# Eight slots instead of four for the tokens and weights of routed tiles, read at the head of VectorE's step

## The chip, the cores and the metric

The kernel runs on one core of one Trainium2 chip. The metric is device time in microseconds (us) of one execution. Three executions of the kernel before took 715.96, 717.88 and 718.94 us, median 717.88.

## The reference, cut to what matters

A transformer block over 2 sequences of 2048 tokens with 256 features: causal linear attention, then a mixture of 8 experts of which each token uses the best two. The changed part is the second half:

```python
xn = rms_norm(layernorm(x), norm_scale)
scores_topk, idx = top_k(xn @ w_router.T, 2)
weights = softmax(scores_topk)
for each of a token's two experts e:
    u, gate = split(xn @ w_up[e].T)          # 256 -> 2 x 512
    out += weights * ((u * silu(gate)) @ w_down[e].T)   # 512 -> 256
x = x + out
```

## The kernel before

Attention and routing come first (to about 350 us). They write each token's normalised row twice, once per chosen expert, into `routed_rows` in HBM, sorted by expert. A row has 260 numbers: 256 features, then the token's number (`TOKEN`), two numbers for its weight (`W_SECOND`, `W_GAP`) and its first expert (`FIRST_EXPERT`).

The routed stage takes these rows in 71 tiles of 128. The first 56 go as 28 pairs (both tiles of one expert), the last 15 as singles. Each engine runs its own `pair_step(t)` and `single_step(t)`; `over_routed` gives every engine the same sequence of steps, with pairs 4 to 23 in a loop of four steps, the others written out. The order on an engine is the order of the code, and engines wait for each other only by semaphores. Step t of a pair:

- **SP** loads a pair's 2 x 128 rows into `xr` (in the trace `rot_parts`), which holds four tiles. `load_pair(t)` waits until `row_weights` of pair t-2 has read the slots.
- **PE** (TensorE): `pair_up(t)` first half, the transposes of pair t+1 out of `xr` (in the trace L1758), `pair_up(t)` second half (24 matmuls a half, L1774), then `pair_down(t-1)` (24 matmuls, L1740).
- **ACT** (ScalarE): silu of the gate (L734), splitting rows and hidden values into a high half (L748, L740).
- **DVE** (VectorE): `pair_hidden` (product of up and gate, L1287, into `hid`, in the trace `attn`), low halves (L1280, L1292), `row_weights` (three small instructions for each tile, L1266 to L1270: they read the four last numbers of a row out of `xr` and leave the token in `token_of` and the weight in `w_row`), and `weigh` (L1275: down product times `w_row` into `y`, in the trace `attn`).
- **POOL** (GpSimd): `add_rows` (L1455), an indirect DMA that adds the 128 rows of `y` onto `out` at the rows that `token_of` names. Two tiles can hold the same token, so the adds of a pair start only when those of the pair before have landed:

```python
for i in range(2):
    pool.wait_ge(added[i], 16 * (t - 1))
```

`token_of` and `w_row` have RING = 4 slots, so pair t writes the slots of pair t-2, and must wait until the adds of pair t-2 have landed. That is the wait `dve.wait_ge(added[u % 2], 16 * landed)` in `row_weights`, with landed = t - 1. PE's `pair_down(t)` for tile i waits for the `weigh` of that tile of pair t-1 (`y_ready`), whose PSUM bank it writes.

A single does the same with 12 + 12 matmuls for up (L1720), transposes of its hidden values (L1483) and 12 matmuls for down. Its adds wait for those of the tile before.

Of the kernel before, what the change touches and what calls it, by code (L numbers as in the profile page):

```python
# [18 lines left out]
RING = 4  # L19
XRING = 8  # L20
PIECE = 512
HALF = P // 2
# [30 lines left out]
def block_kernel(nc, x, x_t, w_qk, w_v, w_o, w_o_rows, norm_scale_col, rope, norm_scale, w_router, w_up, w_down, consts_f, consts_b,  # L53
# [11 lines left out]
    assert experts == 8 and hidden == 512  # L65
    assert paired <= HALF and singles <= HALF and paired % RING == 0
    table_width = HALF + singles
# [3 lines left out]
    with ExitStack() as ctx:  # L71
# [143 lines left out]
        is_first = sb("is_first", [P, 2])  # L215
        w_row = sb("w_row", [P, RING, 1])
        token_of = sb("token_of", [P, RING, 1], U32)

# [209 lines left out]
        def over_routed(eng, pair_step, single_step):  # L428

            body = 4  # L430
            whole = (pairs - 1) // body
            for t in range(-1, body):
                pair_step(t, t % 2)
            with eng.Fori(1, whole) as group:
                for k in range(body):
                    pair_step(group * body + k, k % 2)
            for t in range(whole * body, pairs):
                pair_step(t, t % 2)
            single_step(-1, RING - 1)
            pair_step(pairs, pairs % 2)  # L440
            for t in range(singles + 1):
                single_step(t, t % RING)

# [101 lines left out]
        def _(act):  # L545
# [196 lines left out]

            def pair_step(t, b):
                if alive_pair(t):
                    pair_gate(t, b, 0)
                if alive_pair(t + 1):
                    act.wait_ge(pair_xrT_psum, t + 2)
                    nc.scalar.activation(pair_xT_high[:, 1 - b, :, :], ps_xrT[:, :], ACT.Copy,  # L748
                                         scale=X_SCALE).then_inc(pair_xT_high_ready, 1)
                if alive_pair(t):  # L750
                    pair_hidden_high(t, b, 0)
                    pair_gate(t, b, 1)
                    pair_hidden_high(t, b, 1)

            def single_step(t, u):
# [21 lines left out]
        def _(dve):  # L777
# [480 lines left out]

            def row_weights(at0, n, u, landed):
# [8 lines left out]
                nc.vector.tensor_copy(token_of[:, u, :], xr[:, u, TOKEN:TOKEN + 1].bitcast(U32)).then_inc(w_step, 1)  # L1268
                dve.wait_ge(w_step, 3 * n + 2)
                nc.vector.scalar_tensor_tensor(w_row[:, u, :], is_first[:, u % 2:u % 2 + 1], xr[:, u, W_GAP:W_GAP + 1],  # L1270
                                               xr[:, u, W_SECOND:W_SECOND + 1], ALU.mult, ALU.add).then_inc(w_step, 1)

            def weigh(n, u):
                dve.wait_ge(w_step, 3 * n + 3)
                nc.vector.tensor_scalar(y[:, u, :], ps_down[u % 2][:, 0:dim], w_row[:, u, :], y_unscale[:, :],  # L1275
                                        ALU.mult, ALU.mult).then_inc(y_ready, 1)
# [18 lines left out]

            def pair_step(t, b):
                if alive_pair(t):
                    pair_hidden(t, b, 0)
                if alive_pair(t + 1):
                    pair_rows_low(t + 1, 1 - b)  # L1300
                if alive_pair(t):
                    pair_hidden_low(t, b, 0)
                    dve.wait_ge(pair_loaded[b], 8 * (t - b) + 16)
                    for i in range(2):
                        row_weights(2 * t + i, 2 * t + i, 2 * b + i, t - 1)
                    pair_hidden(t, b, 1)
                    pair_hidden_low(t, b, 1)
                if alive_pair(t - 1):
                    for i in range(2):
                        dve.wait_ge(pair_down_psum, 2 * (t - 1) + i + 1)  # L1310
                        weigh(2 * (t - 1) + i, 2 * (1 - b) + i)

            def single_step(t, u):
                if alive_single(t + 1):
# [15 lines left out]
        def _(pool):  # L1330
# [120 lines left out]

            def add_rows(n, u):
                pool.wait_ge(y_ready, n + 1)
                settle(pool)
                pool.indirect_dma_start(  # L1455
                    out=out[:, :], out_offset=bass.IndirectOffsetOnAxis(ap=token_of[:, u, :], axis=0),
                    in_=y[:, u, :], in_offset=None, compute_op=ALU.add).then_inc(added[u % 2], 16)

            def pair_step(t, b):
                if alive_pair(t - 1):  # L1460
# [3 lines left out]
                    for i in range(2):  # L1464

                        add_rows(2 * (t - 1) + i, 2 * (1 - b) + i)

            def single_step(t, u):
                if alive_single(t - 1):
                    pool.wait_ge(added[0], 16 * (pairs + t // 2))  # L1470
                    pool.wait_ge(added[1], 16 * (pairs + (t - 1) // 2))
                    add_rows(paired + t - 1, (u + 3) % RING)

# [6 lines left out]
        def _(pe):  # L1480
# [310 lines left out]

            def pair_step(t, b):
                e = expert_of(2 * t) if alive_pair(t) else None
# [8 lines left out]

            def single_step(t, u):
                e = expert_of(single_column(t)) if alive_single(t) else None
# [74 lines left out]
```

## Time and profile before

| | before |
|---|---|
| profiled execution, its own time | 716.17 us |
| its span | 714.0 us |
| median of 3 runs | 717.88 us (715.96 to 718.94) |
| PE busy | 623.5 us, 87% of the span |
| DVE busy | 465.9 us, 65% |
| ACT busy | 371.6 us, 52% |
| POOL busy | 332.7 us, 47% |
| granted TensorE clock, 380 to 600 us | 1.00 of full speed |
| PE busy, each 40 us from 380 to 580 us | 35.6 to 37.6 us |

Busy shares of the span are averages over stages. The routed stage fills the second half: pairs from about 356 to 630 us, singles after that. In its windows PE is busy for about nine tenths, VectorE for a little over a half.

### The profile page before, as it was taken

The numbers are of one execution on the slowest core, as the hardware profiler recorded it, in microseconds if no ns is written. First come the engines' busy times: TensorE is split into PE (matmuls) and PEld (weight loads), VectorE is DVE, ScalarE is ACT, GpSimd is POOL, SyncE is SP. The second block draws the span as 40 slices with busy tenths as digits, with TensorE's granted clock in tenths as the row PEclk, the third lists the DMA queues.
The fourth block names the chain that finished last, engine by engine and source line by source line (L and its number), as shares of the span: only waits on it lengthen the run. The fifth ranks groups of instructions, "written<-read, shape, count | busy, mean of one in ns | idle before, by whom it ended". The sixth has DMA issues, their size and how long they took to land.

```text
span 714.0 us, 17509 instructions
## 1 busy us (share of the span) xinstructions
PE 623.5 (87%) x5204; PEld 457.9 (64%) x5205; DVE 465.9 (65%) x1434; ACT 371.6 (52%) x777; POOL 332.7 (47%) x331
## 2 busy tenths in 40 slices
PE   5999999999889898988189999899899989789992
PEld 3666666666656565655168777777777778656661
DVE  4766667888999999995445555555555555455651
ACT  1699887788877877775233333233333323223330
POOL 2544666767668766765403332233333233343332
PEclk9999999999999999999689999999999999999997
DMA  6755522212222122011403333333333333333321
GB/s 210 303 187 179 205 75 75 75 47 74 69 76 90 57 73 68 31 39 61 149 16 62 56 58 53 59 54 49 59 54 57 53 60 59 55 54 59 60 39 22
DMA packets 42835, 56.79 MB, mean 80 GB/s; under 512 B 5489, under 2 KB 38129, under 8 KB 41745
## 3 DMA queue, kind: packets, MB, share of 16 engines
q0 software_dynamic: 13344, 17.97, 14.7%
q1 hardware_dynamic: 24880, 23.51, 11.8%
q10 hardware_dynamic: 4544, 14.48, 5.6%
q8 instruction: 36, 0.59, 0.3%
q14 instruction: 31, 0.25, 0.1%
HBM read 32.59 MB, written 23.35 MB: 78 GB/s over the span
## 4 chain that ended last, share of the span: by engine, by line
DMA 20%; issue 15%; DVE 13%; PE 9%; ACT 4%; POOL 4%; DVEq 1%; ACTq 1%; POOLq 0%; SPq 0%
DMA out<-attn,token_of 19%; DVE attn L1287 3%; POOL out L1455 2%; ACT phi L740 2%; PE bank L1720 2%; DVE attn L1275 2%; PE bank L1740 2%; PE bank L1774 1%; POOL routed_rows L1408 1%; PE bank L1488 1%; DMA rot_parts<-routed_rows 1%; DVE rows L985 1%; PE bank L1483 1%; PE bank L1585 1%; PE bank L1562 1%
## 5 line engine op out<-in xcount | busy, mean ns | idle before, releaser
L1455 POOL DMA_INDIRECT out<-attn,token_of x71 | 110.7, 1559 | 247.5 <-DVE attn L1275 201.4
L1774 PE MATMUL bank<-v_pad,up_sb 128*128 128x256 f16 x1344 | 158.1, 275 | 1.6 <-DVE v_pad L1280 1.5
L1774 PEld LDWEIGHTS bank<-v_pad,up_sb 128*128 x1344 | 132.0, 99 | 19.2 <-issue 2.9
L740 ACT ACTIVATE phi<-attn 128x512 f16<-128x512 f32 x56 | 35.0, 626 | 106.4 <-DVE attn L1287 106.4
L673 ACT ACTIVATE attn<-bank 128x512 f32<-128x512 f32 x128 | 66.1, 603 | 38.0 <-PE bank L1562 38.0
L1740 PE MATMUL bank<-down_sb,phi 128*128 x448 | 80.0, 279 | 4.4 <-DVE attn L1275 4.4
L1408 POOL DMA_INDIRECT routed_rows<-rows,slot_of x64 | 71.2, 1113 | 17.2 <-issue 15.3
L1488 PE MATMUL bank<-wqk_sb,xT 128*128 128x512 f32 x128 | 63.1, 616 | 2.0 <-DVE rot_parts L871 1.4
L1740 PE MATMUL bank<-down_small,xT 128*128 x224 | 62.1, 277 | 0.0
L1344 POOL TENSOR_TENSOR rot<-rot_parts 128x512 f32<-128x512 f32 x32 | 40.5, 1267 | 32.7 <-DVE rot_parts L871 31.4
L1740 PEld LDWEIGHTS bank<-down_sb,phi 128*128 128x128 f16 x448 | 43.8, 98 | 16.3 <-issue 5.2
L1292 DVE SCALAR_TENSOR_TENSOR xT<-phi,attn 128x512 f16<-128x512 f16 x56 | 38.5, 687 | 20.2 <-ACT phi L740 20.2
L1266 DVE TENSOR_TENSOR is_first<-rot_parts,state 128x1 f32<-128x1 f32 x71 | 11.2, 158 | 60.1 <-DMA out<-attn,token_of 56.6
L748 ACT ACTIVATE v_pad<-bank 128x512 f16<-128x512 f32 x28 | 16.7, 597 | 61.0 <-PE bank L1758 61.0
L1287 DVE SCALAR_TENSOR_TENSOR attn<-bank,hid_scale,q_work 128x512 f32<-128x512 f32 x56 | 41.9, 748 | 9.9 <-PE bank L1774 9.8
L734 ACT ACTIVATE q_work<-bank,unscale 128x512 f32<-128x512 f32 x56 | 38.4, 686 | 18.7 <-PE bank L1774 17.9
L1361 POOL TENSOR_TENSOR kacc<-kacc,phi 128x256 f32<-128x256 f32 x30 | 21.9, 731 | 52.7 <-PE bank L1586 52.7
L1280 DVE SCALAR_TENSOR_TENSOR v_pad<-bank,v_pad 128x512 f16<-128x512 f32 x28 | 19.4, 691 | 40.2 <-ACT v_pad L748 40.2
L1275 DVE TENSOR_SCALAR attn<-bank,w_row,y_unscale 128x256 f32<-128x256 f32 x71 | 36.1, 539 | 13.3 <-PE bank L1740 13.2
L1488 PE MATMUL bank<-wv_sb,xT 128*128 128x264 f32 x128 | 35.4, 400 | 9.8 <-DVE rank_prod L995 9.8
L1562 PE MATMUL bank<-q_work,kT 32*128 32x256 f32 x512 | 36.7, 400 | 7.6 <-ACT q_work L658 7.5
L1488 PEld LDWEIGHTS bank<-wv_sb,xT 128*128 128x128 f32 x128 | 24.1, 194 | 29.4 <-issue 27.2
(187 smaller groups left out, 1337.2 us busy)
## 6 DMA issues: line engine op xcount, KB each, us to landing
up_sb<-w_up ACTq DMA_DIRECT2D x8, 1024.0 KB, 5.2
rot_parts<-routed_rows SPq DMA_DIRECT2D x28, 260.0 KB, 2.8
xin<-x SPq DMA_DIRECT2D x32, 128.0 KB, 2.3
xT<-x_t SPq DMA_DIRECT2D x32, 128.0 KB, 3.1
down_sb<-w_down ACTq DMA_DIRECT2D x8, 512.0 KB, 6.9
out<-acc SPq DMA_DIRECT2D x32, 128.0 KB, 2.3
rot_parts<-routed_rows SPq DMA_DIRECT2D x15, 130.0 KB, 2.2
out<-attn,token_of POOLq DMA_INDIRECT x71, 3.8
```

What stands on the lines that cost most here:

```text
L673: nc.scalar.activation(attn[:, g, :, :], ps_scores[g][:, :], ACT.Relu).then_inc(attn_cut, 1)
L740: nc.scalar.activation(pair_hT_high[:, b, h, :, :], hid[:, h, :], ACT.Copy, scale=1 / LOW_SHIFT).then_inc(pair_hT_high_ready, 1)
L1275: nc.vector.tensor_scalar(y[:, u, :], ps_down[u % 2][:, 0:dim], w_row[:, u, :], y_unscale[:, :], ALU.mult, ALU.mult).then_inc(y_ready, 1)
L1287: nc.vector.scalar_tensor_tensor(hid[:, h, :], bank[2 * h + 1][:, :], hid_scale[:, :], sgate, ALU.mult, ALU.mult).then_inc(pair_hid_ready, 1)
L1292: nc.vector.scalar_tensor_tensor(pair_hT_low[:, b, h, :, :], pair_hT_high[:, b, h, :, :], -LOW_SHIFT, hid[:, h, :].rearrange("p (c t) -> p ...
L1344: nc.gpsimd.tensor_tensor(rot[:, :], rot_a[:, :], rot_b[:, :], ALU.add).then_inc(rot_ready, 1)
L1408: pool.indirect_dma_start(out=routed_rows[:, :], out_offset=bass.IndirectOffsetOnAxis(ap=slot_of[:, u, k:k + 1], axis=0), in_=rows[:, u, : ...
L1455: pool.indirect_dma_start(out=out[:, :], out_offset=bass.IndirectOffsetOnAxis(ap=token_of[:, u, :], axis=0), in_=y[:, u, :], in_offset=Non ...
L1488: last = nc.tensor.matmul(dst, lhs(c), rhs(c), start=c == 0, stop=c == chunks - 1)
L1562: last = nc.tensor.matmul(ps_scores[g][:, c * dim:(c + 1) * dim], kT[rows32, c, :], q_pair[rows32, c, :, :], start=False, stop=True, skip_ ...
L1740: last = nc.tensor.matmul(dst, hidden_T, w, start=c == 0 and k == 0, stop=c == HC - 1 and k == 2)
L1774: last = nc.tensor.matmul(dst[:, q * 2 * P:(q + 1) * 2 * P], w[:, part * PIECE + n0:part * PIECE + n0 + P], rows_T[:, b, c, :], start=c == ...
```

## The change

`token_of` and `w_row` get eight slots (WRING), and each step passes a number that counts to four pairs (`q`) or eight tiles (`w`) beside the old one. `row_weights` of pair t now waits for the adds of pair t-4, and stands at the head of VectorE's step, ahead of `pair_hidden(t, b, 0)`. `weigh`, which writes a `y` slot that still rotates over four tiles, gets a wait of its own for the adds of the slot's last user (pair t-3 for the `weigh` of pair t-1). The order of the singles stays, with the same changed waits. No instruction of SP, PE, ACT or POOL changes place.

```diff
+WRING = 8
-        w_row = sb("w_row", [P, RING, 1])
-        token_of = sb("token_of", [P, RING, 1], U32)
+        w_row = sb("w_row", [P, WRING, 1])
+        token_of = sb("token_of", [P, WRING, 1], U32)
...
-            def weigh(n, u):
+            def weigh(n, u, w, landed):
                 dve.wait_ge(w_step, 3 * n + 3)
-                nc.vector.tensor_scalar(y[:, u, :], ps_down[u % 2][:, 0:dim], w_row[:, u, :], y_unscale[:, :],
+                if not (isinstance(landed, int) and landed < 1):
+                    dve.wait_ge(added[u % 2], 16 * landed)
+                nc.vector.tensor_scalar(y[:, u, :], ps_down[u % 2][:, 0:dim], w_row[:, w, :], y_unscale[:, :],
                                         ALU.mult, ALU.mult).then_inc(y_ready, 1)
...
-            def pair_step(t, b):
+            def pair_step(t, q):
+                b = q % 2
                 if alive_pair(t):
+                    dve.wait_ge(pair_loaded[b], 8 * (t - b) + 16)
+                    for i in range(2):
+                        row_weights(2 * t + i, 2 * t + i, 2 * b + i, 2 * q + i, t - 3)
                     pair_hidden(t, b, 0)
                 if alive_pair(t + 1):
                     pair_rows_low(t + 1, 1 - b)
                 if alive_pair(t):
                     pair_hidden_low(t, b, 0)
-                    dve.wait_ge(pair_loaded[b], 8 * (t - b) + 16)
-                    for i in range(2):
-                        row_weights(2 * t + i, 2 * t + i, 2 * b + i, t - 1)
                     pair_hidden(t, b, 1)
                     pair_hidden_low(t, b, 1)
                 if alive_pair(t - 1):
                     for i in range(2):
                         dve.wait_ge(pair_down_psum, 2 * (t - 1) + i + 1)
-                        weigh(2 * (t - 1) + i, 2 * (1 - b) + i)
+                        weigh(2 * (t - 1) + i, 2 * (1 - b) + i, 2 * ((q + 3) % 4) + i, t - 2)
...
                     dve.wait_ge(rows_loaded[u], 4 * (t - u) + 16)
-                    row_weights(single_column(t), paired + t, u, pairs + t // 2 - 1)
+                    row_weights(single_column(t), paired + t, u, w, pairs + t // 2 - 3)
                     hidden_product(t, u)
                 if alive_single(t - 1):
                     dve.wait_ge(down_psum, t)
-                    weigh(paired + t - 1, (u + 3) % RING)
+                    weigh(paired + t - 1, (u + 3) % RING, (w + 7) % WRING, pairs + (t - 1) // 2 - 1)
```

VectorE's order in the step of pair 24 (the first after the loop), in the kernel before; in brackets are the semaphores for which an instruction waits:

```order
L1287 SCALAR_TENSOR_TENSOR attn<-bank,hid_scale,q_work 128x512 [waits pair_sgate_ready,pair_up_psum]
L1280 SCALAR_TENSOR_TENSOR v_pad<-bank,v_pad 128x512 [waits pair_xT_high_ready]
L1292 SCALAR_TENSOR_TENSOR xT<-phi,attn 128x512 [waits pair_hT_high_ready]
L1266 TENSOR_TENSOR is_first<-rot_parts,state 128x1 [waits w_step,added0,pair_loaded0]
L1268 COPY token_of<-rot_parts 128x1
L1270 SCALAR_TENSOR_TENSOR w_row<-is_first,rot_parts 128x1 [waits w_step]
L1266 TENSOR_TENSOR is_first<-rot_parts,state 128x1 [waits w_step,added1]
L1268 COPY token_of<-rot_parts 128x1
L1270 SCALAR_TENSOR_TENSOR w_row<-is_first,rot_parts 128x1 [waits w_step]
L1287 SCALAR_TENSOR_TENSOR attn<-bank,hid_scale,q_work 128x512 [waits pair_sgate_ready,pair_up_psum]
L1292 SCALAR_TENSOR_TENSOR xT<-phi,attn 128x512 [waits pair_hT_high_ready]
L1275 TENSOR_SCALAR attn<-bank,w_row,y_unscale 128x256 [waits w_step,pair_down_psum] x2
```

The same step in the changed kernel (its line numbers are 3 to 5 higher; a second L1280, which waits for `added1`, ends the step):

```order
L1269 TENSOR_TENSOR is_first<-rot_parts,state 128x1 [waits w_step,added0,pair_loaded0]
L1271 COPY token_of<-rot_parts 128x1
L1273 SCALAR_TENSOR_TENSOR w_row<-is_first,rot_parts 128x1 [waits w_step]
L1269 TENSOR_TENSOR is_first<-rot_parts,state 128x1 [waits w_step,added1]
L1271 COPY token_of<-rot_parts 128x1
L1273 SCALAR_TENSOR_TENSOR w_row<-is_first,rot_parts 128x1 [waits w_step]
L1292 SCALAR_TENSOR_TENSOR attn<-bank,hid_scale,q_work 128x512 [waits pair_sgate_ready,pair_up_psum]
L1285 SCALAR_TENSOR_TENSOR v_pad<-bank,v_pad 128x512 [waits pair_xT_high_ready]
L1297 SCALAR_TENSOR_TENSOR xT<-phi,attn 128x512 [waits pair_hT_high_ready]
L1292 SCALAR_TENSOR_TENSOR attn<-bank,hid_scale,q_work 128x512 [waits pair_sgate_ready,pair_up_psum]
L1297 SCALAR_TENSOR_TENSOR xT<-phi,attn 128x512 [waits pair_hT_high_ready]
L1280 TENSOR_SCALAR attn<-bank,w_row,y_unscale 128x256 [waits added0,w_step,pair_down_psum]
```

The six instructions of `row_weights` moved from between the two hidden products to the head of the step, and `weigh` now names `added0` or `added1`.

The end of VectorE's program, the last singles, in the kernel before:

```order
L1255 SCALAR_TENSOR_TENSOR q_work<-q_work,bank 128x512 [waits hT_high_ready]
L1266 TENSOR_TENSOR is_first<-rot_parts,state 128x1 [waits w_step,added0,rows_loaded2]
L1268 COPY token_of<-rot_parts 128x1
L1270 SCALAR_TENSOR_TENSOR w_row<-is_first,rot_parts 128x1 [waits w_step]
L1250 SCALAR_TENSOR_TENSOR attn<-bank,hid_scale,q_work 128x512 [waits hidT_psum,sgate_ready,up_psum]
L1275 TENSOR_SCALAR attn<-bank,w_row,y_unscale 128x256 [waits w_step,down_psum]
```

And in the changed kernel:

```order
L1258 SCALAR_TENSOR_TENSOR q_work<-q_work,bank 128x512 [waits hT_high_ready]
L1269 TENSOR_TENSOR is_first<-rot_parts,state 128x1 [waits w_step,added0,rows_loaded2]
L1271 COPY token_of<-rot_parts 128x1
L1273 SCALAR_TENSOR_TENSOR w_row<-is_first,rot_parts 128x1 [waits w_step]
L1253 SCALAR_TENSOR_TENSOR attn<-bank,hid_scale,q_work 128x512 [waits hidT_psum,sgate_ready,up_psum]
L1280 TENSOR_SCALAR attn<-bank,w_row,y_unscale 128x256 [waits added1,w_step,down_psum]
```

Nothing moved here; only the last `weigh` has one more semaphore to wait for.

## Rows read from the trace of the kernel before

**Rows 1.** Chain that ended last, one round of pairs: start us, us, what

```profile
546.58 0.13 DVE token_of L1268
546.91 0.76 DVE attn L1287
...
548.96 0.55 DVE attn L1275
...
550.26 0.39 POOL out L1455
...
552.12 3.75 DMA out<-attn,token_of
556.10 0.13 DVE token_of L1268
```

**Rows 2.** Waits, 358 to 714 us: us in total, times, longest us

```profile
DVE is_first L1266 <- DMA out<-attn,token_of: 56.6, 47, 2.5
...
PEld bank L1758 <- DMA rot_parts<-routed_rows: 27.9, 25, 2.2
...
PE bank L1740 <- DVE attn L1275: 4.4, 1, 4.4
```

**Rows 3.** Timeline, weight loads of the pair transposes: start, busy us, [idle before]

```profile
370.53 0.42 PEld L1758 LDWEIGHTS bank<-cf,rot_parts 128*128 128x128 f32 x4 [1.43 <-DMA rot_parts<-routed_rows]
378.83 0.47 PEld L1758 LDWEIGHTS bank<-cf,rot_parts 128*128 128x128 f32 x4
387.33 0.42 PEld L1758 LDWEIGHTS bank<-cf,rot_parts 128*128 128x128 f32 x4 [0.21 <-DMA rot_parts<-routed_rows]
396.98 0.42 PEld L1758 LDWEIGHTS bank<-cf,rot_parts 128*128 128x128 f32 x4 [1.31 <-DMA rot_parts<-routed_rows]
...
607.48 0.42 PEld L1758 LDWEIGHTS bank<-cf,rot_parts 128*128 128x128 f32 x4 [1.17 <-DMA rot_parts<-routed_rows]
```

**Rows 4.** Timeline, 508 to 521 us: `row_weights`, transposes, up matmuls

```profile
508.51 0.22 DVE L1270 SCALAR_TENSOR_TENSOR w_row<-is_first,rot_parts 128x1 f32<-128x1 f32 x1
...
512.43 0.42 PEld L1758 LDWEIGHTS bank<-cf,rot_parts 128*128 128x128 f32 x4 [2.15 <-DMA rot_parts<-routed_rows]
...
518.31 2.61 PEld L1774 LDWEIGHTS bank<-v_pad,up_sb 128*128 x24
```

**Rows 5.** Timeline, weight loads of PE where pairs end and singles begin

```profile
618.59 0.21 PEld L1740 LDWEIGHTS bank<-down_sb,phi 128*128 128x128 f16 x2
...
621.21 0.25 PEld L1483 LDWEIGHTS bank<-cf,rot_parts 128*128 128x128 f32 x2
...
626.10 0.23 PEld L1740 LDWEIGHTS bank<-down_sb,phi 128*128 128x128 f16 x2 [4.65 <-issue]
...
630.30 0.25 PEld L1483 LDWEIGHTS bank<-cf,rot_parts 128*128 128x128 f32 x2
```

**Rows 6.** Window: length; PE, PEld, DVE, ACT, POOL busy; granted clock, DMA share, GB/s

```profile
626.00:630.30 4.30, 4.19 (x24) 3.09 (x24) 1.18 (x3) 0.00 (x0) 3.11 (x2) 0.60 0.26 30
```

**Rows 7.** Timeline of the singles: `weigh` on DVE, adds on POOL

```profile
643.38 0.54 DVE L1275 TENSOR_SCALAR attn<-bank,w_row,y_unscale 128x256 f32<-128x256 f32 x1 [0.56 <-PE bank L1740]
...
659.75 1.55 POOL L1455 DMA_INDIRECT out<-attn,token_of  x1 [3.95 <-issue]
...
698.89 0.54 DVE L1275 TENSOR_SCALAR attn<-bank,w_row,y_unscale 128x256 f32<-128x256 f32 x1 [0.56 <-PE bank L1740]
...
705.90 1.55 POOL L1455 DMA_INDIRECT out<-attn,token_of  x1 [3.00 <-DMA out<-attn,token_of]
```

**Rows 8.** Line L1455, the adds: duration ns min/median/max, and landing

```profile
L1455 POOL DMA_INDIRECT out<-attn,token_of x71: 1550/1554/1872, 377.3 to 705.9; - x71
...
DMA to landing us min/median/max: 3.6/3.8/4.5
```

**Rows 9.** Timeline, a token copy while POOL issues an add

```profile
640.22 1.55 POOL L1455 DMA_INDIRECT out<-attn,token_of  x1 [3.61 <-DVE attn L1275]
...
640.78 0.15 DVE L1268 COPY token_of<-rot_parts 128x1 uint32<-128x1 uint32 x1
```

More of the change, by code:

```diff
@@ L65, in block_kernel @@
     assert experts == 8 and hidden == 512
-    assert paired <= HALF and singles <= HALF and paired % RING == 0
+    assert paired <= HALF and singles <= HALF and paired % WRING == 0
     table_width = HALF + singles
@@ L432, in over_routed @@
             for t in range(-1, body):
-                pair_step(t, t % 2)
+                pair_step(t, t % 4)
             with eng.Fori(1, whole) as group:
                 for k in range(body):
-                    pair_step(group * body + k, k % 2)
+                    pair_step(group * body + k, k)
             for t in range(whole * body, pairs):
-                pair_step(t, t % 2)
-            single_step(-1, RING - 1)
-            pair_step(pairs, pairs % 2)
+                pair_step(t, t % 4)
+            single_step(-1, WRING - 1)
+            pair_step(pairs, pairs % 4)
             for t in range(singles + 1):
-                single_step(t, t % RING)
+                single_step(t, t % WRING)
         def single_column(t):
@@ L753, in pair_step, with single_step @@
                     pair_hidden_high(t, b, 1)
-            def single_step(t, u):
+            def single_step(t, w):
+                u = w % RING
                 b = u % 2
@@ L1257, in hidden_low, with row_weights @@
                                                ALU.add).then_inc(hT_low_ready, 1)
-            def row_weights(at0, n, u, landed):
+            def row_weights(at0, n, u, w, landed):
                 if not (isinstance(landed, int) and landed < 1):
@@ L1267, in row_weights @@
                                         ALU.is_equal).then_inc(w_step, 1)
-                nc.vector.tensor_copy(token_of[:, u, :], xr[:, u, TOKEN:TOKEN + 1].bitcast(U32)).then_inc(w_step, 1)
+                nc.vector.tensor_copy(token_of[:, w, :], xr[:, u, TOKEN:TOKEN + 1].bitcast(U32)).then_inc(w_step, 1)
                 dve.wait_ge(w_step, 3 * n + 2)
-                nc.vector.scalar_tensor_tensor(w_row[:, u, :], is_first[:, u % 2:u % 2 + 1], xr[:, u, W_GAP:W_GAP + 1],
+                nc.vector.scalar_tensor_tensor(w_row[:, w, :], is_first[:, u % 2:u % 2 + 1], xr[:, u, W_GAP:W_GAP + 1],
                                                xr[:, u, W_SECOND:W_SECOND + 1], ALU.mult, ALU.add).then_inc(w_step, 1)
-            def weigh(n, u):
+            def weigh(n, u, w, landed):
                 dve.wait_ge(w_step, 3 * n + 3)
-                nc.vector.tensor_scalar(y[:, u, :], ps_down[u % 2][:, 0:dim], w_row[:, u, :], y_unscale[:, :],
+                if not (isinstance(landed, int) and landed < 1):
+                    dve.wait_ge(added[u % 2], 16 * landed)
+                nc.vector.tensor_scalar(y[:, u, :], ps_down[u % 2][:, 0:dim], w_row[:, w, :], y_unscale[:, :],
                                         ALU.mult, ALU.mult).then_inc(y_ready, 1)
@@ L1294, in pair_hidden_low, with pair_step @@
                                                ALU.add).then_inc(pair_hT_low_ready, 1)
-            def pair_step(t, b):
+            def pair_step(t, q):
+                b = q % 2
                 if alive_pair(t):
+                    dve.wait_ge(pair_loaded[b], 8 * (t - b) + 16)
+                    for i in range(2):
+                        row_weights(2 * t + i, 2 * t + i, 2 * b + i, 2 * q + i, t - 3)
                     pair_hidden(t, b, 0)
@@ L1310, in pair_step, with single_step @@
                         dve.wait_ge(pair_down_psum, 2 * (t - 1) + i + 1)
-                        weigh(2 * (t - 1) + i, 2 * (1 - b) + i)
-            def single_step(t, u):
+                        weigh(2 * (t - 1) + i, 2 * (1 - b) + i, 2 * ((q + 3) % 4) + i, t - 2)
+            def single_step(t, w):
+                u = w % RING
                 if alive_single(t + 1):
@@ L1450, in _, with add_rows @@
             pool.wait_ge(spare_zeroed, 16)
-            def add_rows(n, u):
+            def add_rows(n, u, w):
                 pool.wait_ge(y_ready, n + 1)
@@ L1455, in add_rows, with pair_step @@
                 pool.indirect_dma_start(
-                    out=out[:, :], out_offset=bass.IndirectOffsetOnAxis(ap=token_of[:, u, :], axis=0),
+                    out=out[:, :], out_offset=bass.IndirectOffsetOnAxis(ap=token_of[:, w, :], axis=0),
                     in_=y[:, u, :], in_offset=None, compute_op=ALU.add).then_inc(added[u % 2], 16)
-            def pair_step(t, b):
+            def pair_step(t, q):
+                b = q % 2
                 if alive_pair(t - 1):
@@ L1464, in pair_step, with single_step @@
                     for i in range(2):
-                        add_rows(2 * (t - 1) + i, 2 * (1 - b) + i)
-            def single_step(t, u):
+                        add_rows(2 * (t - 1) + i, 2 * (1 - b) + i, 2 * ((q + 3) % 4) + i)
+            def single_step(t, w):
+                u = w % RING
                 if alive_single(t - 1):
@@ L1471, in single_step @@
                     pool.wait_ge(added[1], 16 * (pairs + (t - 1) // 2))
-                    add_rows(paired + t - 1, (u + 3) % RING)
+                    add_rows(paired + t - 1, (u + 3) % RING, (w + 7) % WRING)
             over_routed(pool, pair_step, single_step)
@@ L1790, in pair_down, with pair_step @@
                                   lambda c: pair_hT_low[:, b, c // 2, c % 2, rows]).then_inc(pair_down_psum, 1)
-            def pair_step(t, b):
+            def pair_step(t, q):
+                b = q % 2
                 e = expert_of(2 * t) if alive_pair(t) else None
@@ L1801, in pair_step, with single_step @@
                     pair_down(t - 1, 1 - b)
-            def single_step(t, u):
+            def single_step(t, w):
+                u = w % RING
                 e = expert_of(single_column(t)) if alive_single(t) else None
```

## The prediction

> **What bounds the kernel now.** I began with the chain of work that ended last, because PE's share of busy time (87%) suggests a kernel that PE bounds, and the chain shows whether it is. For the pairs it is not. Through the whole pair stage the chain repeats one round and PE is not in it [rows 1]. A token is read (546.58), the second hidden product runs (546.91), its halves follow, `weigh` of the pair before runs from 548.96 to 549.51, POOL starts the first add at 550.26, the second at 552.12, and that lands 3.75 us later, at 555.87. Then VectorE reads the next token at 556.10: 9.52 us after the last one. So a step lasts as long as this closed loop: weigh, add, landing, `row_weights`, hidden product, weigh. VectorE closes it by waiting in `row_weights` for the adds of pair t-2; the waits list puts 56.6 us on that wait, in 47 pieces [rows 2].
>
> Next, what PE waits for, since PE would be the next bound. The waits list names the loads of rows: 27.9 us before the transposes, in 25 pieces [rows 2]. In the timeline this is a gap of about 1.1 us in nearly every step [rows 3]. Where it comes from is seen in one step [rows 4]: `row_weights` ends at 508.73, which frees the slots for the next load, and the transposes of the loaded rows start at 512.43, 3.7 us later. So PE's gap is the same loop, seen from the other side: late adds, late `row_weights`, late load.
>
> PE's own length of a step comes from the spacing of the transposes [rows 3]. From 396.98 to 607.48 are 22 steps, 9.57 us each. The gaps in them are 27.9 less the first three (1.43, 0.21, 1.31), 24.95 us, or 1.13 a step, which leaves 8.43. A step almost without a gap (378.83 to 387.33) took 8.50 less 0.21, 8.29. It was written out and not in the loop, so I take 8.43 for the loop.
>
> **The change part by part.**
>
> *Eight slots.* `row_weights` of pair t now needs the adds of pair t-4. These landed two steps before. The wait costs nothing, and the loop is open at this point.
>
> *`row_weights` at the head of the step.* Six small instructions. A token's copy to the next hidden product takes 0.33 us [rows 1], with the comparison ahead of it some 0.45 a tile, 0.9 a pair. They now stand between the `weigh` that follows PE's last down product and the first hidden product, which needs PE's next 24 up matmuls, 2.61 us [rows 4]. The `weigh` takes 0.55 [rows 1], so VectorE is ready about 1.5 us after the down products ended, and PE needs 2.6: about 1.1 us of cover. Without that cover it would cost up to 0.9 us a step. I take nothing.
>
> *The load.* It is released at about 1.5 us into PE's step t, and the transposes that need it stand in PE's step t+1, 8.4 + 2.6 us after the start of step t. That leaves 9.5 us for the 3.7 us from slots to transposes [rows 4]. The gap goes: 27.9 us at most. What PE's sequencer needs for the transposes in the loop may be hidden in the gap. The transposes without a gap were in written-out steps [rows 3]. I keep 0.1 us for each of the 20 steps in the loop, 2 us; bounds are 0 and 0.21, the smallest gap shown, so 0 to 4 us. **Term 1: 25.9 us.**
>
> *The end of the pairs.* PE finishes the last steps' work at 621.46 and waits 4.65 us for the `weigh` that follows the late hidden product [rows 2, 5]. Then its 24 down matmuls take 4.20 us (626.10 to 630.30), where the same work took 2.62 before (618.59 to 621.21) [rows 5]: after the idle time the granted clock was at the lower of its two levels, 1.2 GHz, for part of them, 0.60 in the mean of the stretch [rows 6]. Now the last hidden product starts about 0.3 us after the last up matmul, and the `weigh` of the pair before ends 2.60 us after that start (546.91 to 549.51) [rows 1], at 2.9. PE meanwhile does 2.62 us of down products and 0.25 of transposes, 2.87. About 0.2 us of waiting stays, and the clock doesn't fall. **Term 2: 4.65 - 0.2 + 1.58, 6.0 us.** Its bounds are 0, if another wait of over 4 us comes in its place, and 6.2.
>
> *The new wait of `weigh`.* For the `weigh` of pair t-1 the adds of pair t-3 must have landed. POOL starts the adds of pair t-2 only after those of t-3 have landed, which is a step earlier. What stands behind it on VectorE is the next `row_weights` and all of the next step, so it would be dear if it waited. One pair's adds, from `weigh` to landing, take 549.51 to 555.87, 6.4 us [rows 1]. That is below one step of 8.4, so even those of pair t-2 have landed. Nothing.
>
> *The adds as a bound of their own.* They still run one pair after another. A pair's round on POOL is 1.86 us between the two issues [rows 1], 3.8 to landing [rows 8], and about 0.8 from landing to the next issue (the singles' spacing, below, less 3.8): 6.5 us, with the longest issue (1.87) and landing (4.5) of the 71 adds about 7.5 [rows 8]. Both are under 8.43.
>
> *The singles.* Here two things run at one pace. PE gives a tile each 4.63 us (643.38 to 698.89, 12 tiles) and the adds follow each 4.62 us (659.75 to 705.90, 10 tiles) [rows 7]. The change touches neither. But the last pair's adds now start straight behind those of the pair before, so the first single's add may be late: pair 26's second add starts 5.5 us after the last up matmul (2.9 + 0.75 + 1.86), its landing and the release take 4.6, pair 27's second add follows 1.86 later, and 4.6 after it the first single's add, at 16.6. PE has its tile ready at 5.7 (the end of the down products) + 9.9 (630.30 to 640.22) [rows 5, 9], 15.6. Against the kernel before, where it waited for the tile, part of this 1 us comes back at the end. **Term 3: a loss of 0.4 us**, between 0 and 1.
>
> *Sum.* 25.9 + 6.0 - 0.4 = 31.5 us off the profiled execution's 716.17 us (its span is 714.0, 2.2 lie around it): 684.7. The median of the runs before is 1.7 us above the profiled one, so the same sum gives 686.4 by it. I say **685 us**.
>
> **A rule that speaks against it.** In the kernel before, the token copies of the pairs ran when POOL had long issued its adds, and waited for them. Now they follow `weigh` directly, as POOL's issue does 0.75 us after it [rows 1], so the two overlap. The trace has such a pair among the singles: a copy at 640.78 inside an add's issue of 640.22 to 641.77, which took 1.55 us, the median of all 71 [rows 8, 9]. By this row the overlap costs nothing. The Trainium skill (SBUF — State Buffer, "Two separate sides" and "Who interferes with whom") says that a VectorE copy in a two-port mode locks GpSimd out of the port pair that it needs to write DMA descriptors, until the copy ends. By that rule, with two copies of 0.15 us [rows 9], a pair's issue would grow by up to 0.3 us, and the sum would stay the same, since that is under the 1.9 us by which the round is shorter than PE's step. [...]
>
> **Rivals.**
>
> 1. *Something else binds at about 9 us a step.* VectorE's cover of 1.1 us for `row_weights` could be gone if the register instructions that compute its waits in the loop are dear, and then up to 0.9 us a step is exposed on the first hidden product; or ACT and VectorE pass the halves too late. Against it: the cover of 1.1 us exceeds the 0.9 us of `row_weights`' own length, and 9.0 us a step needs 2.6 us for them. For it: the loop's steps cost more than the written-out ones already (8.43 to 8.29). At 9.0 us a step term 1 falls to 12 to 14 us, and the time is about 697.
>
> 2. *The loads come late anyway.* If the gap before the transposes were SP's own or HBM's, the earlier release would not move it. Against it: 3.7 us from freed slots to transposes fits the gap exactly [rows 4]. Then only term 2 stays, and the time is 710, or 716 with no term at all.
>
> 3. *Slower: the adds' round.* The issues and landings stretch when they meet VectorE's copies and a steadier stream of loads. It binds PE from 8.43 us a round, and decides the sign where it passes 9.57 by more than the 6 us of term 2 spread over 25 steps, so at about 9.8. That needs 3.3 us more than the 6.5 worked out. At 10.0 us a round the pairs take 11 us more, and the time is 716.2 + 11 - 6 + 1, 722. The longest issue and the longest landing of 71 together reach 7.5 [rows 8], so it is unlikely.
>
> **How the numbers follow.** My sum: 0.80, between 680 (both terms whole, 34.1 us off 716.2, is 682, less 2 for the run) and 691. Rival 1: 0.12, 691 to 705. Rival 2: 0.04, of which half ends within 0.5% of the time before. Rival 3: 0.04, of which 0.03 is slower and 0.01 within 0.5%. 0.5%, or 3.6 us, is about what a measurement of this kernel can tell from no change. That gives faster 0.94, same 0.03, slower 0.03. The range reaches from 680 to 697, the middle of rival 1, and leaves out about 0.13.
>
> **What the profile after would show.** The wait of `is_first` on the adds is near 0 from 56.6 us. The wait of the transposes on loads is under 4 us from 27.9. The spacing of transposes is 8.4 to 8.5 us; at 9.0 rival 1 holds, and the wait before the first or second hidden product, or before the transposes, names its place. The `weigh` waits for PE's down products where it waited for nothing. The chain runs through PE in the pairs. No wait of over 1 us stands at the end of the pairs, and the down matmuls there are at full clock. If POOL waits for its own adds between pairs, and the spacing is its round, rival 3 holds. I am wrong if the spacing falls as told and the time doesn't: then the singles or what lies ahead of the pairs gave it back.

## The result and the profile after

The changed kernel takes 679.38 us (median of 4 runs, 678.78 to 680.35) against 718.41 us beside it. The ratio is 0.946, with a 95% interval of 0.9428 to 0.9492. On a second occasion it took 679.73 us, ratio 0.9462 (0.9447 to 0.9477). It is faster, by 39 us, where I had told 33 and a range whose lower end was 680.

| | before | after |
|---|---|---|
| profiled execution, span | 716.17, 714.0 us | 678.85, 677.0 us |
| PE busy | 623.5 us, 87% | 611.6 us, 90% |
| spacing of pair transposes | 9.57 us | 8.30 us |
| VectorE waiting for adds in `row_weights` | 56.6 us | 0 |
| PE waiting for loads before pair transposes | 27.9 us | none after the first |

The chain that ended last, over one step of pairs (start us, us, what), answers to [rows 1]. Line numbers of the changed kernel are up to 9 higher:

```profile
560.11 0.44 PE bank L1767 x4
560.55 2.62 PE bank L1783 x24
563.17 2.62 PE bank L1749 x24
565.79 2.62 PE bank L1783 x24
568.41 0.44 PE bank L1767 x4
```

VectorE, the adds and the loads have left it: transposes, up, down, up, transposes, 8.30 us from one to the next, and nothing between them. The waits from 340 to 677 us answer to [rows 2]:

```profile
DVE attn L1292 <- PE bank L1783: 51.3, 55, 4.5
...
POOL out L1462 <- DMA out<-attn,token_of: 45.5, 15, 3.6
...
PE bank L1767 <- DMA rot_parts<-routed_rows: 6.4, 1, 6.4
...
DVE is_first L1269 <- issue: 1.2, 4, 0.3
```

VectorE now waits for PE's up products (51.3 us) and not for adds. The one wait for a load that is left is the stage's first. The timeline of PE's weight loads before the pair transposes (start, us, and in brackets an idle time, if any) answers to [rows 3]:

```profile
377.31 0.47 PEld L1767 LDWEIGHTS bank<-cf,rot_parts 128*128 128x128 f32 x4
385.61 0.47 PEld L1767 LDWEIGHTS bank<-cf,rot_parts 128*128 128x128 f32 x4
...
576.43 0.47 PEld L1767 LDWEIGHTS bank<-cf,rot_parts 128*128 128x128 f32 x4
```

No row has a bracket, and 24 steps from 377.31 to 576.43 take 8.30 us each, all alike. A window in the pairs (length, busy us of PE, PEld, DVE, ACT, POOL, clock, DMA share, GB/s) has PE busy in every moment of 40 us:

```profile
460.00:500.00 40.00, 40.00 (x369) 36.08 (x367) 25.44 (x59) 14.91 (x24) 14.27 (x10) 1.00 0.40 66
```

VectorE and POOL around the head of a step:

```profile
507.91 0.55 DVE L1280 TENSOR_SCALAR attn<-bank,w_row,y_unscale 128x256 f32<-128x256 f32 x1 [0.19 <-PE bank L1749]
508.38 0.15 DVE L1269 TENSOR_TENSOR is_first<-rot_parts,state 128x1 f32<-128x1 f32 x1
...
508.89 0.15 DVE L1271 COPY token_of<-rot_parts 128x1 uint32<-128x1 uint32 x1
509.07 0.22 DVE L1273 SCALAR_TENSOR_TENSOR w_row<-is_first,rot_parts 128x1 f32<-128x1 f32 x1
510.37 0.75 DVE L1292 SCALAR_TENSOR_TENSOR attn<-bank,hid_scale,q_work 128x512 f32<-128x512 f32 x1 [1.07 <-PE bank L1783]
```

`row_weights` runs from 508.38 to 509.29, 0.9 us, and the hidden product behind it waits 1.07 us more for PE: the cover that the prediction put at 1.1. POOL's adds, in the same kernel:

```profile
508.48 1.55 POOL L1462 DMA_INDIRECT out<-attn,token_of  x1 [4.87 <-DVE attn L1280]
```

```profile
L1462 POOL DMA_INDIRECT out<-attn,token_of x71: 1550/1554/1617, 375.9 to 669.0; - x71
...
DMA to landing us min/median/max: 3.6/3.9/5.2
```

The copy at 508.89 lies inside the issue that began at 508.48, and the issue takes its 1.55 us. In 24 of the 28 pairs a copy lies inside the first add's issue; these 24 issues take 1.554 us in the mean, and the 47 others 1.551.

The end of the pairs answers to [rows 5]: transposes of the first and of the second single, with the last down matmuls between.

```profile
589.97 0.25 PEld L1492 LDWEIGHTS bank<-cf,rot_parts 128*128 128x128 f32 x2
...
593.35 0.25 PEld L1492 LDWEIGHTS bank<-cf,rot_parts 128*128 128x128 f32 x2
```

From one to the other are 3.38 us, where it was 621.21 to 630.30, 9.09 us.

### The profile page after: what moved, and what is told of

Its sections match the earlier page's. It is cut to its first block, busy times and chain, and to the rows that moved or that the text cites. A ratio compares the mean times of both kernels' runs of the same rounds, so it can differ in the third digit from the quotient of the medians.

```text
span 677.0 us, 17527 instructions
## 1 busy us (share of the span) xinstructions
PE 611.6 (90%) x5204; PEld 461.6 (68%) x5205; DVE 468.2 (69%) x1434; ACT 371.9 (55%) x777; POOL 332.4 (49%) x331
## 4 chain that ended last, share of the span: by engine, by line
PE 39%; DMA 10%; DVE 7%; issue 6%; POOL 2%; ACT 2%; ACTq 1%; POOLq 0%; DVEq 0%; SPq 0%
PE bank L1783 22%; PE bank L1749 11%; DMA out<-attn,token_of 9%; PE bank L1767 2%; PE bank L1497 1%; POOL routed_rows L1415 1%; PE bank L1571 1%; DVE rows L988 1%; PE bank L1594 1%; DVE down_sb L1133 1%; DVE down_small L1139 1%; DVE rot_parts L874 0%; POOL out L1462 0%; PE bank L1595 0%; ACT attn L674 0%
## 5 line engine op out<-in xcount | busy, mean ns | idle before, releaser
L1292 DVE SCALAR_TENSOR_TENSOR attn<-bank,hid_scale,q_work 128x512 f32<-128x512 f32 x56 | 42.1, 751 | 51.3 <-PE bank L1783 51.3
L1749 PE MATMUL bank<-down_sb,phi 128*128 x448 | 75.2, 273 | 0.1
L1280 DVE TENSOR_SCALAR attn<-bank,w_row,y_unscale 128x256 f32<-128x256 f32 x71 | 38.5, 542 | 15.5 <-PE bank L1749 15.3
L1729 PE MATMUL bank<-up_sb,q_work 128*128 x180 | 41.3, 379 | 0.0
L1571 PEld LDWEIGHTS bank<-q_work,kT 32*128 32x128 f32 x512 | 23.1, 184 | 20.4 <-ACT q_work L659 13.5
L1497 PEld LDWEIGHTS bank<-wqk_sb,xT 128*128 128x128 f32 x128 | 21.7, 189 | 21.4 <-issue 20.4
```

The costliest lines, as they stand in the source:

```text
L1292: nc.vector.scalar_tensor_tensor(hid[:, h, :], bank[2 * h + 1][:, :], hid_scale[:, :], sgate, ALU.mult, ALU.mult).then_inc(pair_hid_ready, 1)
L1497: last = nc.tensor.matmul(dst, lhs(c), rhs(c), start=c == 0, stop=c == chunks - 1)
L1571: last = nc.tensor.matmul(ps_scores[g][:, c * dim:(c + 1) * dim], kT[rows32, c, :], q_pair[rows32, c, :, :], start=False, stop=True, skip_ ...
L1729: last = nc.tensor.matmul(dst[b][:, :], rows_T[:, b, c, :], w[:, part * PIECE:(part + 1) * PIECE], start=k == 0, stop=k == len(products) - 1)
L1749: last = nc.tensor.matmul(dst, hidden_T, w, start=c == 0 and k == 0, stop=c == HC - 1 and k == 2)
```

## The experiments

All were timed beside the kernel before. The first undoes the new order and the second the new slots.

**Slots without the new order.** `row_weights` goes back between the hidden products; eight slots and both waits stay.

```diff
 pair_step(t, q):   # VectorE
-    dve.wait_ge(pair_loaded[b], 8 * (t - b) + 16)
-    for i in range(2):
-        row_weights(2 * t + i, 2 * t + i, 2 * b + i, 2 * q + i, t - 3)
     pair_hidden(t, b, 0)
...
     pair_hidden_low(t, b, 0)
+    dve.wait_ge(pair_loaded[b], 8 * (t - b) + 16)
+    for i in range(2):
+        row_weights(2 * t + i, 2 * t + i, 2 * b + i, 2 * q + i, t - 3)
     pair_hidden(t, b, 1)
```

> The changed kernel with its eight slots and its new waits, but row_weights back between the two hidden products of VectorE's step. Theory: the gain is that VectorE no longer waits for the adds of pair t-2, so the slots alone bring it. The load is then released about 5.5 us later in the step than in the changed kernel, but some 4.8 us are left for the 3.7 us from freed slots to transposes. Expected 679 to 682 us, spacing of the pair transposes 8.3 us, no wait of the transposes over 0.3 us a step. Rival: the place of row_weights carries part of the gain; then the transposes wait for loads again and the time lies at 690 or above.

Measured: 681.21 us, ratio 0.9488 (0.9472 to 0.9504). The spacing is 8.30 us in all 25 steps from pair 2's transposes on. Of the transposes only pair 2's waited:

```profile
370.96 0.42 PEld L1767 LDWEIGHTS bank<-cf,rot_parts 128*128 128x128 f32 x4 [1.08 <-DMA rot_parts<-routed_rows]
379.26 0.47 PEld L1767 LDWEIGHTS bank<-cf,rot_parts 128*128 128x128 f32 x4
```

So the slots carry the gain, 37 of the 39 us. For the rest I ran both kernels side by side, five rounds each. (What the second expectation calls the transposes of pair 3 are those of pair 2.)

> The changed kernel as it is, beside the one with the slots alone, on the same chip: 679.4 us, within 1 us.

> Eight slots, row_weights at its old place, once more. It gave 681.2 us where the changed kernel gave 679.4, on different occasions, and its trace has one gap of 1.08 us at the transposes of pair 3 that the changed kernel's has not. Theory: the place of row_weights is worth that one gap, so the time lies 1.1 us, between 0.5 and 2, above the changed kernel's. Rival: it is worth nothing, and the two lie within 0.5 us.

Measured: 679.73 us (0.9462, 0.9447 to 0.9477) for the changed kernel and 680.38 us (0.9484, 0.9471 to 0.9497) for the slots alone. The medians are 0.65 us apart, the intervals overlap slightly. The gap at pair 2's transposes is there again in the trace of the slots alone, 1.25 us. The place of `row_weights` is worth 2 us at most; whether it is worth anything is not settled.

**The new order without the slots.** Tokens and weights are indexed over four tiles again, on VectorE and POOL, and `row_weights` waits for pair t-2 at the head of the step.

```diff
-        row_weights(2 * t + i, 2 * t + i, 2 * b + i, 2 * q + i, t - 3)
+        row_weights(2 * t + i, 2 * t + i, 2 * b + i, 2 * b + i, t - 1)
...
```

> The changed kernel's order (row_weights at the head of VectorE's step), but four slots for tokens and weights, so that row_weights of pair t waits for the adds of pair t-2 there. Theory: the closed loop gets longer, since these adds start only at the end of VectorE's step t-1 and land 6.4 us after weigh, and now all of step t stands behind the wait. From weigh: 6.4 to the landing, 0.9 row_weights, 0.75 + 1.4 for each of the hidden products and its halves, 0.55 weigh and 0.7 row halves, about 12 us a step; 25 steps at 3.7 us more than the changed kernel give about 770 us. Rival: the place alone is worth something by itself; then the time is below the 718 us of before.

Measured: 771.13 us, ratio 1.0743 (1.0719 to 1.0767), with an average spacing of 11.66 us. VectorE in one step:

```profile
502.94 0.99 DVE L1280 TENSOR_SCALAR attn<-bank,w_row,y_unscale 128x256 f32<-128x256 f32 x2
508.26 0.16 DVE L1269 TENSOR_TENSOR is_first<-rot_parts,state 128x1 f32<-128x1 f32 x1 [4.33 <-DMA out<-attn,token_of]
...
509.99 0.16 DVE L1269 TENSOR_TENSOR is_first<-rot_parts,state 128x1 f32<-128x1 f32 x1 [1.25 <-DMA out<-attn,token_of]
...
519.94 0.16 DVE L1269 TENSOR_TENSOR is_first<-rot_parts,state 128x1 f32<-128x1 f32 x1 [4.33 <-DMA out<-attn,token_of]
```

It stands still from 503.93 to 508.26, with all of the step's work behind the wait, and the next step's wait ends 11.68 us later, at 519.94. The closed loop is what the theory says: with the same wait for pair t-2 a step takes 11.7 us or 9.6, by where the wait stands. PE's granted clock fell as well, to 0.87 in about every second step (PE stands idle for 3.15 us before 511.99), but VectorE has no wait for PE between 508.26 and 519.94, so the clock isn't what sets the step.

**A late load alone.** The prediction's first term had missed by 5 us (below), of which 2 were what I had kept back and 3 came from PE's own part of the step, 8.43 us before and 8.30 after. To see where that came from, the changed kernel gets its gap back without its closed loop.

```diff
 load_pair(t, b):   # SP
     sp.wait_ge(w_step, 6 * (t - 1))
+    if not (isinstance(t, int) and t < 3):
+        sp.wait_ge(y_ready, 2 * t - 5)
```

> The changed kernel, but SP's load of pair t waits in addition for weigh of the first tile of pair t-3 (from pair 3 on). Nothing on VectorE changes and its loop through the adds stays open; only the load is late, by about as much as before: some 3.7 us ahead of the transposes' time less 1.1. What is open is why the step of before, less its gap at the transposes, was 8.43 us and the changed kernel's is 8.30. Theory A: a stop of PE at the transposes costs more than the gap itself, because the instructions behind it then reach PE late; spacing less gap is 8.4 or more, and the time about 710 us. Theory B: the 0.13 us belonged to the closed loop (late hidden products) and not to the stop; spacing less gap is 8.30, and the time about 707 us.

Measured: 711.08 us, ratio 0.9897 (0.9875 to 0.9918). The waits and the transposes:

```profile
PEld bank L1769 <- DMA rot_parts<-routed_rows: 29.3, 25, 1.7
```

```profile
378.52 0.42 PEld L1769 LDWEIGHTS bank<-cf,rot_parts 128*128 128x128 f32 x4 [1.22 <-DMA rot_parts<-routed_rows]
...
608.68 0.42 PEld L1769 LDWEIGHTS bank<-cf,rot_parts 128*128 128x128 f32 x4 [0.95 <-DMA rot_parts<-routed_rows]
```

24 steps of 9.59 us with 28.1 us of gaps (29.3 less 1.22), 1.17 each, leave 8.42: theory A. The gap alone, with VectorE free of the adds, brings back the 0.12 us that the changed kernel had lost, and all of the time but the end of the pairs: 711.1 against 718.2 before.

The 0.12 us are a mean. The steps less their gaps run from 8.29 to 8.74 us, and from 427.15 to 579.71 they repeat with the four steps of the loop: two of the four cost 0.12 to 0.31 us beyond 8.30, two 0.06 at most. The gap of pair 2 in the slots alone, 1.08 us, cost nothing beyond itself (370.96 to 379.26 is 8.30). In the timeline of PE's weight loads the extra stands mostly in the down matmuls of the step: from their start to the next up matmuls are 2.75 us in the mean of the 24 steps, and 2.62 in the changed kernel. A part stands in the 24 up matmuls straight after the stop, 2.67 against 2.62. The first down matmuls of a step of the late load:

```profile
525.97 0.22 PEld L1751 LDWEIGHTS bank<-down_sb,phi 128*128 128x128 f16 x2
526.22 0.10 PEld L1751 LDWEIGHTS bank<-down_small,xT 128*128 128x128 f16 x1
526.36 0.23 PEld L1751 LDWEIGHTS bank<-down_sb,phi 128*128 128x128 f16 x2
```

The changed kernel, which never stops:

```profile
505.15 0.21 PEld L1749 LDWEIGHTS bank<-down_sb,phi 128*128 128x128 f16 x2
505.37 0.10 PEld L1749 LDWEIGHTS bank<-down_small,xT 128*128 128x128 f16 x1
505.47 0.21 PEld L1749 LDWEIGHTS bank<-down_sb,phi 128*128 128x128 f16 x2
```

The three loads take 0.39 us there and 0.32 here. In the costliest step of the late load, 8.74 us without its gap, the down matmuls follow the start of the up matmuls by 2.89 us, with an idle time in which PE's weight loads waited for nothing that the profile shows:

```profile
398.61 2.61 PEld L1785 LDWEIGHTS bank<-v_pad,up_sb 128*128 x24
401.50 0.23 PEld L1751 LDWEIGHTS bank<-down_sb,phi 128*128 128x128 f16 x2 [0.29 <-issue]
```

**A longer gap, and no loop on PE.** Two more ask what the 0.12 us depend on: the length of the stop, or the register instructions of PE's loop.

```diff
-        sp.wait_ge(y_ready, 2 * t - 5)
+        sp.wait_ge(y_ready, 2 * t - 4)
```

> As the late load, but released by weigh of the second tile of pair t-3, some 0.73 us later, so that the gap at the transposes grows from 1.17 to about 1.9 us. The late load gave a spacing less gap of 8.42 us against 8.30 without a gap: a stop of PE costs 0.12 us beyond itself. Theory A1: that is a fixed cost for each stop; spacing less gap stays at 8.42, and the time is 711 + 25 times 0.73, about 729 us. Rival A2: it grows with the length of the stop; then spacing less gap is 8.49 or more, and the time above 731 us.

Measured: 752.89 us, 1.0483 (1.0439 to 1.0528), which neither theory gives. The gaps came out at 2.34 us a step (58.0 us in 25, the first of them 1.90) where I had expected 1.9, and the windows of single steps (length, then as above) show a second thing:

```profile
391.42:403.49 12.07, 10.18 (x76) 8.28 (x76) 5.32 (x13) 3.12 (x5) 3.11 (x2) 0.86 0.22 41
403.49:415.15 11.66, 8.95 (x76) 7.32 (x76) 5.25 (x13) 3.12 (x5) 3.11 (x2) 1.00 0.39 56
...
438.28:448.99 10.71, 8.84 (x76) 7.22 (x76) 5.34 (x13) 3.12 (x5) 3.11 (x2) 1.00 0.28 47
```

In 7 of the 24 steps the granted clock was 0.86 in the mean, so partly at the lower of its two levels, and such a step takes 9.90 us without its gap. The other 17 average 8.42 without it (8.29 to 8.73), as with half the gap. So the mean extra cost of a stop didn't grow with the stop, as A1 has it, and the clock adds 7 times 1.5 us. The sum then closes: 679.4 + 25 times (2.34 + 0.12) + 10 is 751.

PE written out, with the late load:

```diff
-            over_routed(pe, pair_step, single_step)
+            for t in range(-1, pairs):
+                pair_step(t, t % 4)
+            single_step(-1, WRING - 1)
+            pair_step(pairs, pairs % 4)
+            for t in range(singles + 1):
+                single_step(t, t % WRING)
```

> As the late load (gap about 1.17 us a step), but PE's program of the routed stage is written out for all 28 pairs, with no loop and no waits or addresses computed in registers. Theory B1: the 0.12 us beyond the gap are PE's register instructions of the loop, which a stop brings into the open; then spacing less gap falls to 8.30, and the time to about 708 us. Rival B2: they are instructions that reach PE late after any stop, loop or not; then it stays between 8.36 and 8.42, as in the steps of before that stood outside the loop, and the time between 709 and 711 us.

Measured: 723.04 us (716.76 to 725.14 in 5 runs), 1.0043 (0.9999 to 1.0087). The time is above both theories, since some loads landed late (at most 5.0 us after issue, 3.3 in the late load with the loop) and the clock fell after two of the longer gaps. The gaps come to 36.0 us instead of 29.3, and two steps take 11.00 and 9.90 us without their gaps:

```profile
476.67 0.42 PEld L1769 LDWEIGHTS bank<-cf,rot_parts 128*128 128x128 f32 x4 [1.31 <-DMA rot_parts<-routed_rows]
488.50 0.71 PEld L1769 LDWEIGHTS bank<-cf,rot_parts 128*128 128x128 f32 x4 [3.51 <-DMA rot_parts<-routed_rows]
500.74 0.42 PEld L1769 LDWEIGHTS bank<-cf,rot_parts 128*128 128x128 f32 x4 [1.24 <-DMA rot_parts<-routed_rows]
```

The windows of the steps after the gaps of 3.51, 2.71 and 2.44 us show that the length of the gap alone doesn't tell whether the clock falls (0.77, 1.00, 0.85):

```profile
488.50:500.74 12.24, 11.27 (x77) 8.91 (x77) 5.24 (x13) 3.12 (x5) 2.51 (x2) 0.77 0.14 25
540.41:549.93 9.52, 8.62 (x76) 7.33 (x76) 5.30 (x13) 3.12 (x5) 2.54 (x2) 1.00 0.24 44
589.45:600.63 11.18, 10.18 (x76) 8.28 (x76) 5.18 (x13) 3.12 (x5) 2.53 (x2) 0.85 0.22 38
```

The undisturbed stretch tells what was asked. From 390.12 to 476.67 are 9 steps of 9.62 us with 11.16 us of gaps, which leave 8.38. So a stop costs 0.08 us in the mean without the loop, and the loop's registers carry about 0.04 of the 0.12. That difference is smaller than the one between single steps (8.29 to 8.47 here), so it is a rough figure. Why the loads landed late was not shown; the written-out program fetches more instructions by DMA (49 packets against 36 on that queue), which is a suspicion.

The control, the changed kernel with PE written out:

> The changed kernel with PE's program of the routed stage written out for all 28 pairs, as a control for the late load with PE written out. In the changed kernel PE never stops in the pairs and its step is 8.30 us; if no register work is exposed there, this gives 8.30 us and 679.4 us within 1.5 us. If the loop itself still costs something, it is faster by up to 1 us.

Measured: 682.18 us, 0.9496 (0.9462 to 0.953), at the same 8.30 us a step in the pairs. The step is as expected, so no register work is exposed on PE as long as it doesn't stop; the time is 2.8 us above what I had expected, outside the 1.5. Its profiled execution lost 2.6 us behind the last pair, with PE as early as in the changed kernel: the adds of the singles ended later, and why was not shown.

**Stricter waits.** Both waits of VectorE for adds, one pair earlier.

```diff
-        row_weights(2 * t + i, 2 * t + i, 2 * b + i, 2 * q + i, t - 3)
+        row_weights(2 * t + i, 2 * t + i, 2 * b + i, 2 * q + i, t - 2)
...
-        weigh(2 * (t - 1) + i, 2 * (1 - b) + i, 2 * ((q + 3) % 4) + i, t - 2)
+        weigh(2 * (t - 1) + i, 2 * (1 - b) + i, 2 * ((q + 3) % 4) + i, t - 1)
```

> The changed kernel with both of its waits one pair stricter: row_weights of pair t waits for the adds of pair t-3 (six slots would do for that), weigh of pair t-1 for the adds of pair t-2. Singles as in the changed kernel. Theory (the prediction's step on the new wait): the adds of pair t-2 land some 6.4 us after their weigh, 8.3 us ahead of the next one, so both waits are met and the time stays at 679.4 us within 1 us. Rival: weigh waits for landings above 5 us, which stretch the step; then 682 us or more, with a wait of weigh on the adds in the trace.

Measured: 682.53 us, 0.951 (0.9493 to 0.9526), 3 us more, where I had expected none. All 25 steps from pair 2's transposes on keep 8.30 us, so in the pairs both waits are met. The loss stands behind them, in the timeline of the first single:

```profile
594.16 0.54 DVE L1280 TENSOR_SCALAR attn<-bank,w_row,y_unscale 128x256 f32<-128x256 f32 x1 [3.73 <-DMA out<-attn,token_of]
...
596.51 0.41 DVE L1243 SCALAR_TENSOR_TENSOR q_work<-bank,q_work 128x256 f16<-128x256 f32 x1
...
597.05 0.20 PEld L1492 LDWEIGHTS bank<-cf,rot_parts 128*128 128x128 f32 x2 [2.03 <-issue]
```

In the changed kernel pair 27's two `weigh` start 2.6 and 3.4 us after pair 26's first and second (592.35 and 593.66 after 589.72 and about 590.3), as PE does nothing between their down products but two transposes, and the adds of pair 26 need 6.4. Behind the waiting `weigh` stands the row half (L1243) that PE needs for its next transposes, and after PE's stop its matmuls run slower, at a granted clock of 0.69 from 599 to 603 us. In the chain of the same kernel 12 up matmuls of the first single take 3.79 us, and those of a later one 2.59:

```profile
599.15 3.79 PE bank L1729 x12
...
609.77 2.59 PE bank L1729 x12
```

To part the two waits, only that of `row_weights` was made stricter:

> The changed kernel, with only row_weights' wait one pair stricter (adds of pair t-3, for which six slots would do); weigh's wait as in the changed kernel. With both stricter the time was 682.5 us, and the trace put the loss on one weigh at the end of the pairs. Theory: it was weigh's wait alone, and this one is 679.4 us within 1 us. Rival: row_weights' wait has a part; then 681 us or more.

Measured: 680.36 us, 0.9469 (0.944 to 0.9498), 8.30 us a step, as expected. So six slots would do here, and the loss was `weigh`'s.

## Why the prediction was wrong, point by point

The way in which the change works came out as predicted: VectorE's wait, PE's gaps and the stop at the end of the pairs went. The step that failed is the size of term 1: it was too small, and the range was set too close to it. By the spans of the two profiled executions:

| term | predicted | measured | from |
|---|---|---|---|
| 1, PE's gaps in the pairs | 25.9 | 31.05 | transposes of pair 27: 607.48 and 576.43 |
| 2, the end of the pairs | 6.0 | 5.9 | 607.48 to 630.30, 576.43 to 593.35 |
| 3, the singles | -0.4 | 0.05 | 630.30 to 714.0, 593.35 to 677.0 |
| sum | 31.5 | 37.0 | 714.0 less 677.0 |

*Term 1* is the step that failed, twice in the same direction. I kept back 0.1 us a step for what the transposes might need in the loop when they no longer wait: 2 us; they need nothing. And I took 8.43 us, the step of before less its gap, for PE's own work, and told a spacing of 8.4 to 8.5, though two steps in my rows showed 8.30 (370.53 to 378.83, without a gap) and 8.29, and I set them aside as a matter of the loop. The changed kernel's step is 8.30 in the loop and outside it. The 0.13 us were not PE's work but came with the stops: the late load brings them back (8.42), a gap of twice the length doesn't add to them (8.42), and a written-out PE program keeps part of them (8.38). By this mean 25 stops are some 3 us.

*The loop through the adds* is shown as the bound of before: the slots alone open it and give 681.2 us or 680.4, the order alone makes it longer and gives 771. *The load* was the place where PE felt it: the late load alone gives 711.

*`row_weights` at the head* costs nothing; its cover was 1.07 us, where I had worked out 1.1. *`weigh`'s new wait* costs nothing either, and it is met by more than a pair in the steps. But the sentence that even the adds of pair t-2 have landed holds for the steps only. At the end of the pairs it is false, and a wait that relied on it cost 3 us (the stricter waits).

*The adds' round* stayed below PE's step, though with less to spare than told: the longest landing was 5.2 us, where I had taken 4.5. In the singles the adds are what the time ends on: 15 waits of one add for the one before, 45.5 us. Term 3 came out at 0.05 us where I had told a loss of 0.4, and a PE that is earlier there would bring nothing.

*The rule on the shared port pair.* A copy now lies inside the issue of nearly every pair's first add, and the 71 issues took 1.55 us in the median and 1.62 at most, where they had taken 1.55 and 1.87. A copy of one element a partition cost these issues nothing that the rows show (1.554 against 1.551 us). The Trainium skill (SBUF — State Buffer, "Who interferes with whom") lets a VectorE copy in a two-port mode block GpSimd until it ends. No growth of that kind stands in the rows of this case; whether these copies ran in such a mode the profile doesn't show.

*The range.* Its lower end, 680, was term 1 at 27.9 and little else. It left out that the own length of PE's step was itself uncertain, between the 8.29 and 8.43 that both stood in the rows; 25 times that difference is 3.5 us, and with it the range begins at 676.5. Besides, the profiled execution of before was at the fast end of its runs (716.17; the median beside the changed kernel is 718.41), which makes the medians' difference 39.0 where the spans' is 37.0.

## What to carry to other kernels

Where an engine waits for a buffer slot that another engine's DMA still reads, count the slots against the whole round of that DMA: here four more slots of 128 tokens and 128 weights opened a loop through VectorE, POOL and the landing of the adds that cost 37 us. To price what PE gains from a stop that goes away, take its step from rows in which it doesn't stop at all, since a stop cost more than its own length here. And look at a wait's slack where the loop ends as well as in its middle: steps are shorter there, and what stands behind the wait may be another stage's work.

## What the runs showed of the hardware that I had not expected

Stops of PE at a semaphore, of 1.2 or of 2.3 us, cost 0.12 us beyond themselves in the mean of 24 or 17 steps, from nothing to 0.44 in single ones. The extra depends on the place in PE's program more than on the length of the stop: in the late load it repeats with the four steps of the loop. It stands in the matmuls and weight loads after the stop, mostly in those that start some 2.6 us after PE went on (2.75 us for the down matmuls instead of 2.62). That these instructions reach PE late because it could not run ahead is my reading, and not shown. The runs show the place and the size, and that about a third of it goes when the loop is written out.

Where stops of 2.3 us stood in every step of 11.2 us, the granted clock was 0.86 in 7 of 24 steps, 1.5 us each, though PE worked for 8.8 us between them. Stops of 1.2 us in steps of 9.6 left it at 1.00 over 200 us. A stop of 2.71 us with the written-out program left it at 1.00 too, and one of 2.44 did not (0.85).
